# A state-space mixer and a mixture of experts: the last stores of the mixer awaited later, the token choice re-ordered and written out, the first expert's tokens gathered as whole rows

**Trace summary.** One profiled execution on the slowest core, in us unless ns is written; L12 is line 12 of the kernel. 1 busy time (PEld: TensorE's weight loads), 2 busy tenths in 40 slices (PEclk: granted clock), 3 DMA queues, 4 the chain that ended last, 5 costly groups with the idle time before them and its releaser, 6 DMA issues.

```text
span 2372.5 us, 33368 instructions
## 1 busy us (share of the span) xinstructions
PE 2160.0 (91%) x10591; PEld 1736.0 (73%) x10591; DVE 1655.6 (70%) x3064; ACT 979.2 (41%) x1607; POOL 1121.8 (47%) x1349
## 2 busy tenths in 40 slices
PE   7989999999999002999999999999999999999996
PEld 5657777777777001888888888888888888888885
DVE  6845555554545585777878878878877887878774
ACT  4742323333231101445445445545445445545542
POOL 5544757565665504333643643643543543553423
PEclk8989999999999555999999999999999999999998
DMA  7652525253422206776876886886886886887870
GB/s 256 198 174 92 172 102 182 94 179 111 163 109 90 64 0 130 129 156 136 179 164 134 177 168 136 175 169 135 170 178 131 169 176 136 167 173 136 172 147 36
DMA packets 372649, 341.76 MB, mean 144 GB/s; under 512 B 34017, under 2 KB 298225, under 8 KB 371473
## 3 DMA queue, kind: packets, MB, share of 16 engines
q1 hardware_dynamic: 342352, 254.62, 49.2%
q0 software_dynamic: 27328, 84.41, 11.9%
q10 hardware_dynamic: 2816, 0.80, 0.2%
HBM read 237.92 MB, written 101.83 MB: 143 GB/s over the span
## 4 chain that ended last, share of the span: by engine, by line
PE 60%; DVE 1%; POOL 1%; issue 1%; DMA 0%; ACT 0%; POOLq 0%; DVEq 0%
PE bank L1363 59%; PE bank L1391 1%; POOL e_xe L1679 1%; POOL out_dram L1727 0%; DVE e_both L1561 0%; DVE e_six L1587 0%; DMA e_xe<-xn,e_idx_part 0%; DVE e_hot_hi L1510 0%; DVE e_xet L1504 0%; DVE e_xt L1499 0%; DVE e_done L1596 0%; DVE e_done L1593 0%; ACT e_xet L1445 0%; DVE e_hot_tok L1517 0%; DVE e_fold L1600 0%
## 5 line engine op out<-in xcount | busy, mean ns | idle before, releaser
L1363 PE MATMUL bank<-e_xet,e_w 128*128 128x512 f32 x3072 | 737.9, 390 | 33.9 <-DVE e_xet L1504 33.9
L1363 PE MATMUL bank<-e_w,e_hr 128*128 128x512 f32 x3072 | 738.7, 390 | 0.0
L1363 PEld LDWEIGHTS bank<-e_xet,e_w 128*128 128x128 f32 x3072 | 578.5, 188 | 154.2 <-issue 34.0
L1363 PEld LDWEIGHTS bank<-e_w,e_hr 128*128 128x128 f32 x3072 | 574.7, 188 | 118.0
L1432 ACT ACTIVATE e_h<-bank,b 128x512 f32<-128x512 f32 x256 | 176.3, 689 | 709.8 <-issue 493.2
L1493 DVE TENSOR_TENSOR e_hr<-e_h,e_hr 128x512 fp32r<-128x512 f32 x256 | 177.6, 694 | 298.1 <-ACT e_hr L1434 297.9
L1679 POOL DMA_INDIRECT e_xe<-xn,e_idx_part x256 | 307.0, 1199 | 156.8 <-issue 86.6
L824 PE MATMUL bank<-m_xt,w_in 128*128 128x512 f32 x1536 | 376.2, 401 | 1.4 <-DVE m_xt L1012 1.4
L824 PEld LDWEIGHTS bank<-m_xt,w_in 128*128 128x128 f32 x1536 | 288.1, 190 | 68.3 <-DVE m_xt L1012 1.8
L1698 POOL DMA_INDIRECT rows<-e_both,e_idx_acc x60 | 61.8, 1029 | 351.4 <-DVE e_both L1561 338.4
L1425 ACT CAST e_w<-e_w1t 128x512 fp32r<-128x512 f32 x256 | 158.1, 617 | 119.6 <-DVE e_w2t L1480 119.6
(11 more groups left out here) (276 smaller groups left out, 2310.7 us busy)
## 6 DMA issues: line engine op xcount, KB each, us to landing
e_w1n<-in_L_ffn_fc_weight_dram SPq DMA_DIRECT2D x256, 256.0 KB, 7.0
e_w2n<-in_L_ffn_fc_weight_dram SPq DMA_DIRECT2D x256, 256.0 KB, 8.0
xg<-in_L_attn_x_dram SPq DMA_DIRECT2D x32, 1024.0 KB, 8.8
rows<-m_zero SPq DMA_DIRECT2D x16, 1056.0 KB, 8.5
out_dram<-m_v SPq DMA_DIRECT2D x16, 1024.0 KB, 4.3
rows<-m_v SPq DMA_DIRECT2D x16, 1024.0 KB, 6.5
xn<-m_xn SPq DMA_DIRECT2D x16, 1024.0 KB, 5.3
toep<-decay SPq DMA_DIRECT2D x32, 276.0 KB, 8.2
```

What stands on the lines that cost most here:

```text
L1363: ins = pe.matmul(bank, w, m, start=first_mm and n == 0, stop=last_mm and n == len(ops) - 1)
```

**Old kernel.**

| | us |
|---|---|
| time, median of 3 runs (lowest to highest) | 2374.91 (2374.70 to 2375.52) |
| profiled execution's own time | 2374.32 |
| its span | 2372.5 |
| TensorE busy in the span | 2160.0 (91%) |
| VectorE busy | 1655.6 (70%) |
| ScalarE busy | 979.2 (41%) |
| GpSimd busy | 1121.8 (47%) |
| `prepare` and `mixer` | 0 to 792.5 |
| `choose` | 792.5 to 896.7 |
| `experts` up to its first product | 896.7 to 940.2 |
| 16 experts | 940.2 to 2372.5 |

**Task.**

```python
def reference(...):
    x = L0_attn_x                                        # (4, 2048, 512) f32
    x = x + _layernorm(attn(_layernorm(x)))
    return x + _layernorm(ffn(_layernorm(x)))

def attn(x):                                             # a state-space mixer, D = 512, S = 16
    xz = layernorm_with_gain(x) @ W_in.T + b_in
    x_proj, z = split(xz); z = silu(z)
    B_proj = x_proj @ W_B.T * dt.mean()
    x_mean = causal_convolution_over_L(B_proj, A_mean)   # 16 channels
    y = (x_mean @ W_C.T + D_skip * x_proj) * z
    return y @ W_out.T + b_out + x

def ffn(x):                                              # 8192 tokens, 16 experts, capacity 512 each
    xn = rmsnorm(x) * norm_weight
    logits = xn @ router_weight.T + router_bias
    probs = softmax(logits, axis=-1)
    _, idx = top_k(logits.T, 512)                        # each expert takes its 512 highest tokens
    h = gelu(xn[idx] @ fc1_weight.T + fc1_bias)          # 512 -> 2048
    y = h @ fc2_weight.T + fc2_bias                      # 2048 -> 512
    gates = take_along_axis(probs.T, idx)
    output = scatter_add(y * gates); gate_sums = scatter_add(gates)
    return where(gate_sums > 0, output / gate_sums, output)
```

**Patch.**

- In `prepare` the moments of two more groups come ahead of the bias products; the bias product on TensorE is at group 5 and not 3, the decay means from group 7 and not 6.
- In `mixer` SyncE no longer awaits the last stores; it does so in `choose`.
- In `choose` the row maximum comes first, the turning of fc1's bias last, the halving steps are written out with constant semaphore values in place of loops of five, and all of them count on the float32 scores, with no bfloat16 copy of the upper halves.
- In `experts` expert 0's tokens come by 4 gathers of whole rows (2 KB each) in place of 16 gathers of parts (512 B each), and TensorE turns them by products with the identity, each into 32 partitions of a bank, in place of VectorE's block transposes. ScalarE and VectorE read the banks.

```diff
@@ prepare, constants and VectorE @@
-        BIAS_AT, MEAN_AT, SCALE_AT = 3, 6, 11
+        BIAS_AT, MEAN_AT, SCALE_AT = 5, 7, 11
...
-            stats(1)
-            stats(2)
+            for g in range(1, 5):
+                stats(g)
             dve.wait_ge(loaded, LOADS)
             for i in range(DT):
                 dve.tensor_tensor_reduce(junk, wn[:, i], b_row[:], 1.0, bin_[:, i:i + 1], ALU.mult, ALU.add,
...
-            stats(3)
+            stats(5)
             for i in range(DT, 2 * DT):
...
-            stats(4)
+            stats(6)
             dve.wait_ge(bias_summed, 1)
...
-            for g in range(5, GROUPS):
+            for g in range(7, GROUPS):
                 stats(g)
@@ mixer, SyncE @@
             sp.dma_start(xnv[GROUPS - 1], xn[:]).then_inc(xn_out, 16)
-            sp.wait_ge(x1_out, 32 * GROUPS)
-            sp.wait_ge(xn_out, 16 * GROUPS)
-            sp.wait_ge(acc_zeroed, 16 * GROUPS)
@@ choose @@
-        HIGH = 15
-        BITS, UNROLL = 31, 5
+        BITS = 31
...
                 sp.dma_start(by_tile[:, g], prob[:, g * SEG:(g + 1) * SEG]).then_inc(probs_out, 16)
+            sp.wait_ge(c.x1_out, 32 * GROUPS)
+            sp.wait_ge(c.xn_out, 16 * GROUPS)
+            sp.wait_ge(c.acc_zeroed, 16 * GROUPS)
             sp.wait_ge(probs_out, 16 * G)
...
-            pool.wait_ge(made, 3)
+            pool.wait_ge(highest, 1)
...
+            act.wait_ge(shifted, 1)
+            act.activation(prob[:], prob[:], ACT.Exp).then_inc(exped, 1)
             act.wait_ge(turned, 2)
             act.copy(c.b1[:].rearrange("p e t -> p (e t)"), c.bank[4][:, 0:E * FT]).then_inc(settled, 1)
-            act.wait_ge(shifted, 1)
-            act.activation(prob[:], prob[:], ACT.Exp).then_inc(exped, 1)
...
             ins.then_inc(turned, 1)
+            pe.wait_ge(made, 2)
...
+            total(1, same)
+            for n in range(2, BITS + 2):
+                total(n, same)
+            total(BITS + 2, same)
+            total(BITS + 3, before)
+            total(BITS + 4, before)
             pe.wait_ge(loaded, 16 * 2 * DT)
             for h in range(2):
                 ins = pe.transpose(c.bank[4][:, h * P:(h + 1) * P], b1n[:, h], c.ident[:])
             ins.then_inc(turned, 1)
-            pe.wait_ge(made, 2)
...
-            total(1, same)
-            with pe.Fori(0, HIGH // UNROLL) as r:
-                for k in range(UNROLL):
-                    total(2 + r * UNROLL + k, same)
-            total(2 + HIGH, same)
...
+            dve.tensor_reduce(row[:], logits, AX_X, ALU.max).then_inc(highest, 1)
             dve.wait_ge(iotas, 10)
...
-            dve.tensor_reduce(row[:], logits, AX_X, ALU.max).then_inc(made, 1)
...
             tally(ALU.is_ge, 0.0)
-            dve.tensor_copy(upper[:].bitcast(U16), score[:].bitcast(U16).rearrange("p (n h) -> p n h", h=2)[:, :, 1]).then_inc(own_sem, 1)
-            own.n += 1
...
-            with dve.Fori(0, HIGH // UNROLL) as r:
-                for k in range(UNROLL):
-                    step(r * UNROLL + k, upper)
-            step(HIGH, score)
-            with dve.Fori(0, (BITS - HIGH - 1) // UNROLL) as r:
-                for k in range(UNROLL):
-                    step(HIGH + 1 + r * UNROLL + k, score)
+            for i in range(BITS):
+                step(i)
@@ experts @@
+        rows0 = xe[:].rearrange("p n q -> p (n q)").rearrange("p (t d) -> p t d", t=CT)
...
+            def turn_first_rows():
+                pe.wait_ge(xe_in, 16 * CT)
+                for k in range(DT):
+                    for t in range(CT):
+                        for i in range(DT):
+                            at0 = P * i + BLK * k
+                            ins = pe.matmul(c.bank[k][BLK * i:BLK * (i + 1), t * P:(t + 1) * P], rows0[:, t, at0:at0 + BLK],
+                                            c.ident[:], start=True, stop=True)
+                    ins.then_inc(xe_turned, 1)
...
             make_list(0)
             fold_list(0)
+            turn_first_rows()
...
             for d in range(DT):
-                token_heads(0, 0, d)
+                act.wait_ge(xe_turned, d + 1)
+                act.activation(xet[0][:, 0, d], c.bank[d][:], ACT.Copy, scale=c.nw[:, d:d + 1]).then_inc(xe_head, 1)
...
-                    need(dve, xe_in, 16 * NT * (e + 1))
+                    need(dve, xe_in, 16 * NT * e + 16 * CT)
...
+                if first(e):
+                    ins.then_inc(idx_ready, 1)
                 dve.tensor_scalar(low[:], lst[:, 1], float(DT), part_no[:, 0:1], ALU.mult, ALU.add).then_inc(low_ready, 1)
+                if first(e):
+                    return
...
             for d in range(DT):
-                turn_tokens(0, d)
-                if d > 0:
-                    token_tails(0, 0, d - 1)
-            token_tails(0, 0, DT - 1)
+                dve.wait_ge(xe_head, d + 1)
+                dve.scalar_tensor_tensor(xet[1][:, 0, d], c.bank[d][:], c.nw[:, d:d + 1], f32(xet[0][:, 0, d]),
+                                         ALU.mult, ALU.subtract).then_inc(xe_tail, 1)
...
-            fetch(0, 0)
+            pool.wait_ge(idx_ready, 1)
+            for t in range(CT):
+                at = bass.IndirectOffsetOnAxis(ap=idx[:, 0, t:t + 1], axis=0)
+                pool.indirect_dma_start(out=rows0[:, t], out_offset=None, in_=c.xn.ap(), in_offset=at,
+                                        bounds_check=N - 1).then_inc(xe_in, 16)
```

More of the change, by code:

```diff
@@ L147, in __init__ @@
         self.x_in = [ctx.enter_context(nc.semaphore(f"x_in{i}")) for i in range(GT)]
+        self.x1_out, self.xn_out, self.acc_zeroed = (
+            ctx.enter_context(nc.semaphore(n)) for n in ("x1_out", "xn_out", "acc_zeroed"))
         self.mixed_out = [ctx.enter_context(nc.semaphore(f"mixed_out{i}")) for i in range(2)]
@@ L759, in mixer @@
         small = sb("m_small", [P, 11, GT])
-        names = ("started xm_in0 xm_in1 acc_zeroed x1_out xn_out centred x_turned xt_head xt_tail "
+        names = ("started xm_in0 xm_in1 centred x_turned xt_head xt_tail "
                  "xm_head xm_ready z_done z_ready y_done gated y_head y_tail o_done v_ready v_stats v_scaled "
@@ L763, in mixer @@
                  "m_pool_own m_dve_own").split()
-        (started, xm_in0, xm_in1, acc_zeroed, x1_out, xn_out, centred, x_turned, xt_head, xt_tail,
+        (started, xm_in0, xm_in1, centred, x_turned, xt_head, xt_tail,
          xm_head, xm_ready, z_done, z_ready, y_done, gated, y_head, y_tail, o_done, v_ready, v_stats, v_scaled,
@@ L768, in mixer @@
         x_in, xm_in = c.x_in, [xm_in0, xm_in1]
+        x1_out, xn_out, acc_zeroed = c.x1_out, c.xn_out, c.acc_zeroed
         tiled = lambda ap: ap.rearrange("(g t p) d -> g p t d", t=GT, p=P)
@@ L1092, in choose @@
         score = sb("c_score", [P, SEGLEN])
-        upper = sb("c_upper", [P, SEGLEN], BF16)
         junk = sb("c_junk", [P, SEGLEN], BF16)
@@ L1105, in choose @@
         b1n = sb("c_b1n", [P, 2, P])
-        (iotas, made, own_sem, loaded, shifted, exped, probs_ready, probs_out, pool_own, turned, counted, totalled, settled,
+        (iotas, highest, made, own_sem, loaded, shifted, exped, probs_ready, probs_out, pool_own, turned, counted, totalled, settled,
          pos_ready, pos_turned) = sems(
-            nc, ctx, *["c_" + n for n in "iotas made own loaded shifted exped probs_ready probs_out pool_own turned counted "
+            nc, ctx, *["c_" + n for n in "iotas highest made own loaded shifted exped probs_ready probs_out pool_own turned counted "
                        "totalled settled pos_ready pos_turned".split()])
@@ L1172, in _ @@
             ins.then_inc(turned, 1)
[L1173 to L1176, removed]
             pe.wait_ge(made, 2)
@@ L1183, in _ @@
             total(1, same)
-            with pe.Fori(0, HIGH // UNROLL) as r:
-                for k in range(UNROLL):
-                    total(2 + r * UNROLL + k, same)
-            total(2 + HIGH, same)
-            with pe.Fori(0, (BITS - HIGH - 1) // UNROLL) as r:
-                for k in range(UNROLL):
-                    total(3 + HIGH + r * UNROLL + k, same)
+            for n in range(2, BITS + 2):
+                total(n, same)
             total(BITS + 2, same)
@@ L1193, in _ @@
             total(BITS + 4, before)
+            pe.wait_ge(loaded, 16 * 2 * DT)
+            for h in range(2):
+                ins = pe.transpose(c.bank[4][:, h * P:(h + 1) * P], b1n[:, h], c.ident[:])
+            ins.then_inc(turned, 1)
             pe.wait_ge(pos_ready, 1)
@@ L1224, in _, with step @@
             BIT_STEPS = 6
-            def step(i, of):
-                tally(ALU.is_ge, cand[:].bitcast(F32), of=of)
+            def step(i):
+                tally(ALU.is_ge, cand[:].bitcast(F32))
                 dve.tensor_tensor(thr[:], thr[:], take[:], ALU.bitwise_xor).then_inc(own_sem, 1)
@@ L1539, in index @@
                     rows = slice(BLK * r, BLK * (r + 1))
```

(8 more changed lines are left out.)

**Estimate beforehand.** The prediction took the serial stages ahead of the experts' first product, each waiting for the one before, as the bound. Its terms, 4 + 4 + 2.7 + 9 + 12, about 31 us, gave 2344 us, range 2335 to 2355.

**Effect.** Change in run time: -1.8%.

The kernel after takes 2331.32 us (median of 4 runs, 2329.71 to 2335.21); beside it the kernel before took 2374.80 (median of 4). The ratio is 0.9819, 95% interval 0.9802 to 0.9836: 1.8% faster, 43.5 us by the medians. The span of the profiled execution went from 2372.5 to 2327.9 us, 44.6 less.

The account below looks back on a forecast made before the run.

Parts of the forecast that it names:

- The rule: Ahead of the experts' first product: little overlaps there, so what is saved should come off the end whole.
- the wait for the bias products: In `prepare`: TensorE idles 5.20 us; most of that wait goes, with 4 us taken as the saving.
- the halving steps: In `choose`: 31 steps, written out, go from 2.49 us each to about 2.2, saving 9 us.
- what lies behind the first product: In `experts`, from the first product to the end: the prediction's sum has no term for it.
- a wait that would remain: In `prepare`: only most of the 5.20 us wait is gone two groups later, so 4 us was taken.
- three waits of the loop body: In `choose`: three register waits of about 0.1 us in a looped step, where constant waits elsewhere cost 0.03.
- The slower supply of straight-line code: In `choose`: slower supply of written-out instructions could eat half of the 9 us expected from the steps.
- The mixer's last stores: At the mixer's end: without awaiting completion, the choice starts some 0.3 us after the last store's issue, saving 4 us.
- The opening of the choice: In `choose` before its first step: the 1.58 us copy, 1.21 us row maximum and bias-load wait leave the path, 2.7 us.
- The gathers: In `experts`' opening: four gathers issue in 5 us instead of 21; the first product starts near 928, saving 12 us.

Follow-up runs that it names:

- one loop of two turns: The kernel after with VectorE's first 30 halving steps in a loop of two turns of 15, one step behind it: 2344.55 us, ratio 0.9877 to the kernel before.

**Why the prediction was right in its direction and wrong in its size.**

The forecast was 31 us faster, to 2344 us, no lower than 2335; the kernel took 2331.3 us, 43.5 us less than before. The main cause of the 43.5 us is that five pieces of serial time ahead of the experts' first product shrank, and what they lost came off the end whole: 9.9 us around a wait of TensorE and the low clock behind it, 3.9 of stores no longer awaited, 1.2 in the opening of the choice, 13.4 in its 31 steps and 11.5 in the opening of the experts. That is 39.9 of the 44.6 us by which the profiled span fell; the other 4.7 lie behind the first product. The experts behind take the same time piece by piece (TensorE's 81.70 us and 5.54 us stretches in the chain of waits are the same in both), so nothing was given back later. The rule, that such savings come off the end whole, held. What failed were the sizes of three terms, and for the steps the cause as well: the wait for the bias products was priced without the low clock behind it, the halving steps were laid to registers where doubled waits were the larger cost, and what lies behind the first product was put at nothing. Three parts were measured alone: the preparation's 10.2 us, the experts' 14.4, and the loops put back into the new kernel 12.9. The stores and the choice's opening were not; their 3.9 and 1.2 us are read from the timelines.

**The wait for the bias products was priced without the clock behind it.** The forecast took 4 us for a wait of 5.20 us. That part of the change alone made the kernel 10.2 us faster (ratio 0.9958, 0.9944 to 0.9972). After the wait, TensorE ran with a granted clock of 0.50 (1.2 GHz): the turning of a group took 3.65 us in place of 1.94, the projection 1.94 in place of 1.06. From the start of the bias product to the start of the second turning behind it, 8.72 us passed, and 4.90 with no wait ahead. That is 3.82 us on top of the wait itself, and a run that only filled the wait with unread products, with the bias product about as late as before, had 2.1 of them back (6.58 us). The forecast also kept back 1.2 us for a wait that would remain; none remained, and the later decay means met no wait either (0.70 before). The sum of 5.20, 3.82 and 0.70 is 9.7. In the pair of profiles the last store of the mixer is issued 9.90 us earlier. That it is so near to 9.7 is chance: TensorE was 2.1 us later in the profile after already before it reached the bias products, and about 2.2 us came back between `prepare` and the mixer's first products (0.9 in short waits of the convolution, 1.3 in how soon the clock rose), and both scatter from run to run.

**The halving steps: right place, wrong cause, and too small.** The forecast saw waits of 0.1 us in the loop body against 0.03 elsewhere, and laid them to registers: 2.2 us a step, 9 us. A step went from 2.37 us to 2.03, and the 31 from 77.37 to 63.95 us, 13.4 us, the largest piece of the gain. The larger cost was the doubled wait. The looped kernel had, ahead of every wait against a register, another wait that is always satisfied, since its semaphore has long been at its value; added to the written-out steps with constants, such waits made the new kernel 9.9 us longer (2341.2 us), and a step 0.27 us. The registers add 0.07 us a step. The forecast counted three waits of the loop body; the fourth, ahead of `take`, also lost time (0.18 us to 0.08), and that is mainly where the registers cost. By an estimate from the 30 steps that had stood in loops, the 13.4 us are 8.1 for the doubled waits, 2.1 for the registers and 3.2 for the rest: the turns of the loops, and 0.9 by chance, since two exclusive ors are held up beside GpSimd in the kernel before (by 0.50 and 1.15 us) and one in the kernel after (by 0.72). The loops of five took 0.8 us more than one loop of two turns; how much of that is the jumps is not separated. The slower supply of straight-line code that the forecast feared did not come: 31 steps of 2.03 make 62.9, and 63.95 were measured, with that one hold-up and a last exclusive or of 0.2 us in it. The Trainium skill, "Perfetto Trace Analysis", section "Identifying Dependency Chains", says that an instruction which waits on several engines may have instructions for the further wait conditions put ahead of it. This trace agrees: with the doubled waits VectorE has 124 such instructions, four a step, where the kernel after has none.

**The mixer's last stores: right.** 4 us were forecast for stores that are no longer awaited, 3.92 came: the choice starts 0.77 us after the last store's issue in place of 4.69. The store itself lands 4.3 us after its issue, as before (4.2), now while the choice is at work.

**The opening of the choice: too much, by 1.5 us.** 2.7 us were forecast for the copy, the row maximum and the bias loads that leave the path; 1.15 came. All three did leave it. But GpSimd, released earlier by the earlier maximum, now works beside VectorE there: a comparison on 128 columns took 1.83 us in place of 0.23, and an exclusive or on one column 0.91 in place of 0.16, and each ends within 0.1 us of a GpSimd operation of 1.97 or 1.25 us that began before it. About 1.0 us of the first is on the path, as the next count could not have started before the scores' copy ended at 781.72, and 0.75 of the second; by this estimate the opening would have saved 2.9 us without them, near the forecast. The same meeting can be seen at different offsets in the steps: beside one GpSimd operation of 1.93 us, an exclusive or that otherwise takes 0.15 us took 0.56, 0.87, 1.30 and 1.57 us in four of the kernels, and ended within 0.03 us of it in each. The Trainium skill, "SBUF — State Buffer", section "SBUF: two separate sides", has VectorE and GpSimd share a pair of ports as an exclusive lock, held for a whole instruction, for VectorE operations of certain modes or with two inputs in SBUF. These pairs agree. Another one does not: beside a GpSimd operation of 10.58 us that reads two inputs, the 15 exclusive ors of five steps took 0.15 to 0.16 us as ever. No run moved the GpSimd work out of the opening, so what it costs there is argued and not shown.

**The gathers: right, by luck, as errors cancel.** 12 us were forecast from the stage's start to the first product for four gathers of whole rows turned on TensorE, 11.5 came, and 10.0 in a kernel with this part alone, where the turning took 6.49 us in place of 5.09. The issue of four gathers took 5 us, as said; that of the 16 had taken 23.8 and not the 21 that the forecast named, which does not enter its sum. The rows landed at 893.5, 8.6 us after the last issue, where about 6 were assumed, with the weight loads on the same DMA engines; the turning took 5.1 us and not 7; and the first gather was issued 0.8 us earlier into the stage (11.26 us in place of 12.03), which the forecast left out.

**Behind the first product nothing was forecast, and 4.7 us came.** 2.45 of them are the clock again: the first 24 instructions took 5.71 us at a granted clock of 1.00 in place of 8.16 at 0.68, since the turning keeps TensorE busy ahead of them. With the old gathers, and unread products on TensorE in the place of the turning, they took 5.69. Another 1.9 us lie between the start of the last scatter, the timeline's last instruction, and the end of the span: 6.5 us in every kernel that has the new opening of the experts, 8.4 in every one that lacks it, for a reason that stays open, as it does for the remaining 0.4.

The terms that were too small are the wait (4, and 9.9 came), the steps (9, and 13.4), and the products behind the opening (0, and 4.7), together 15.0 us; those that were too large are the choice's opening, the gathers and, by 0.1, the stores, 2.1 us. The difference of 12.9 is what lies between the terms' sum of 31.7 and the 44.6 by which the span fell.

**What to carry to other kernels.**

Price a wait of TensorE as the wait and the slow pieces behind it: look up the granted clock and the same piece's duration after the wait and elsewhere (here 3.8 us on a wait of 5.2). In a chain of instructions of 0.2 us, count the wait instructions and not only the work: a second wait that is always satisfied cost 0.03 to 0.09 us each time here, 0.27 us for the four of a step, so a loop whose waits need a helper can be worth writing out. And an engine released earlier may work beside another where it did not, as GpSimd did here: ask which instructions it will meet.

**What the runs showed of the hardware that was not expected.**

- A satisfied wait in front of another wait cost VectorE 0.08 to 0.09 us at three of four places (0.17 to 0.25 us from one operation's start to the next) and 0.03 at the fourth, and registers in place of constants only 0.07 us for four waits.
- Written-out code of 31 steps, some seven VectorE operations each, ran with 1.0 us in all beyond 31 times its steady step of 2.03 us, 0.7 of it in one exclusive or held up beside GpSimd.
- An exclusive or of VectorE, 0.15 us by itself, took 0.56 to 1.57 us beside a GpSimd operation of 1.93 us, each time to that operation's end; beside one of 10.58 us it took 0.15 to 0.16.
- The time from the start of the last scatter of the output to the end of the span is 6.5 us in every kernel that has the change's part in `experts` (2321.40 to 2327.9 in the kernel after, 2352.78 to 2359.3 with this part alone), and 8.4 us in every kernel that lacks it (2364.08 to 2372.5 before; 8.4 to 8.5 in the three others), though the scatters are the same. It makes up the last 1.9 us of the gain, and why is open: no instruction of the timeline starts behind that scatter.
